# Linear attention with a mixture of experts: keys turned outside TensorE, loads and scatters in smaller pieces

## The diff under test

- The keys of every step but the first are turned without TensorE: VectorE transposes blocks of 32 x 32, a DMA stores them to DRAM (`keys_turned`), four DMAs load them back with partitions and blocks exchanged, and ScalarE copies them into the order of the chunks. The rows of the experts already go this way.
- In TensorE's list both halves of the key and value projection stand together, and the scores come later: before the query projection in a slot without experts, between the two expert pairs in a slot with them.
- In VectorE's list the new transpose and the update of the state come ahead of the decay of the scores; in expert slots that decay moves further back.
- A head's weights are loaded in five parts, one per slot, by the sync queue, whose list is now one loop over the slots.
- Rows to scatter are loaded by GpSimd, one tile ahead. Waits on the work of slots spread the scatter so that the four tiles of a group go out over three slots, four indirect DMAs at a time; the gathers of the combine are split two and two.

The diff, cut to its core:

```diff
+        kz = keep("kz", [P, BLK, CH, TB])
+        kT_by_group = keep("kT_by_group", [P, BLK, CH, TB])
+        kT = keep("kT", [P, CH, BLK, TB])
+        kz_back = kz_dram.rearrange("s (a i) b m -> s b i a m", i=TB)
...
# sync queue
+            def load_head(h, part):
+                if part == 0:
+                    sp.wait_ge(w_ready, h)
+                if part < KD:
+                    sp.dma_start(w[:, part, 0:3 * HD], wqkv[h][:, part, :]).then_inc(raw_loaded, 16)
+                if part == 2:
+                    sp.dma_start(w[:, :, 3 * HD:4 * HD], wgate[h]).then_inc(raw_loaded, 16)
...
+            def store_keys(i):
+                sp.wait_ge(kz_ready, i)
+                sp.dma_start(kz_dram[i % 2], kz[:].rearrange("p b c j -> p b (c j)")).then_inc(kz_stored, 16)
+            def load_keys(i):
+                sp.wait_ge(kz_stored, 16 * i)
+                sp.wait_ge(kT_ready, i)
+                for b in range(BLK):
+                    sp.dma_start(kT_by_group[b * TB:(b + 1) * TB, :, :, :].rearrange("p a c j -> p a (c j)"),
+                                 kz_back[i % 2, b]).then_inc(kT_loaded, 16)
...
+            for s in range(SLOTS + 1):
+                if EXPERT0 < s <= EXPERT1:
+                    pair_done(q0 - 1)
...
+                if 1 <= s < NSTEP:
+                    store_keys(s)
...
+                if EXPERT0 - 1 <= s < EXPERT1:
+                    load_rows(q0 + 4)
+                if experts:
+                    pair_done(q0)
+                if 1 <= s < NSTEP:
+                    load_keys(s)
...
# GpSimd
+            def spread(q, r):
+                s = ROUTE0 + 3 * q + 1
+                if r == 1:
+                    pool.wait_ge(tanh_done, s + 1)
+                if r == 2:
+                    pool.wait_ge(q_silu, s + 2)
+                if r == 3 and q < NSB - 1:
+                    pool.wait_ge(v_silu, s + 3)
...
                 for r in range(CH):
+                    spread(q, r)
+                    load_rows(q * CH + r + 1)
                     pool.wait_ge(row_loaded[r], 16 * (q + 1))
...
                 for k in range(TOPK):
+                    if t >= 2 and k == TOPK // 2:
+                        pool.wait_ge(q_silu, COMBINE[t - 2] + 1)
...
# ScalarE
-            def copy_kT(i):
-                act.wait_ge(kT_mm, i + 1)
-                act.copy(kT[:], bank[2][:]).then_inc(kT_ready, 1)
+            def copy_kT(j):
+                act.wait_ge(s_mm, j)
+                if j == 0:
...
+                else:
+                    act.wait_ge(kT_loaded, 16 * BLK * j)
+                    act.copy(kT[:].rearrange("p c a j -> p a c j"), kT_by_group[:]).then_inc(kT_ready, 1)
...
                     silu_kv(s, 0)
-                if projects:
                     silu_kv(s, 1)
+                if attends and not experts:
+                    copy_kT(s - 1)
...
                 if experts:
+                    copy_kT(s - 1)
                     result(q0)
...
# VectorE
+            def turn_keys(i):
+                dve.wait_ge(k_silu, i + 1)
+                dve.wait_ge(v_silu, i + 1)
+                dve.wait_ge(kz_stored, 16 * (i - 1))
+                dve.transpose(kz[:], kv[i % 2][:, :, 0:HD].rearrange("p c (b i) -> p b c i", i=TB)).then_inc(kz_ready, 1)
...
-                if attends:
-                    decay_scores(s - 1)
+                if 1 <= s < NSTEP:
+                    turn_keys(s)
+                if attends:
+                    update_state(s - 1)
                 if experts:
                     gated(q0)
-                if attends:
-                    update_state(s - 1)
+                if attends and not experts:
+                    decay_scores(s - 1)
                 if projects:
                     decay_keys(s)
...
                     add_out(s - 2, 0)
+                if experts:
+                    decay_scores(s - 1)
                 if projects:
                     decay_queries(s)
...
# TensorE
                     project_kv(s, 0)
-                if attends:
-                    scores(s - 1)
+                    project_kv(s, 1)
...
-                if projects:
-                    project_kv(s, 1)
-                if experts:
-                    gate_up(q0)
...
                     keys_values(s - 1)
+                if experts:
+                    gate_up(q0)
                 if delivers:
                     project_out(s - 2, 0)
+                if attends and not experts:
+                    scores(s - 1)
+                if projects:
+                    project_q(s)
                 if experts:
                     down(q0)
-                if projects:
-                    project_q(s)
+                    scores(s - 1)
+                    gate_up(q0 + 1)
                 if attends:
                     attend(s - 1)
-                if experts:
-                    gate_up(q0 + 1)
                 if delivers:
                     project_out(s - 2, 1)
                 if projects:
                     project_g(s)
-                    turn_keys(s)
+                if s == 0:
+                    turn_keys(0)
```

More of the change, by code:

```diff
@@ L48 @@
 assert len(COMBINE) == NT
-HEAD_BEFORE_ROWS = {2: 2, 5: 3, 7: 4}
 TB = 32
@@ L66, in lightning_moe @@
     xz_dram = nc.dram_tensor("rows_turned", [2, P, BLK, 4 * TB], F32, kind="Internal").ap()
+    kz_dram = nc.dram_tensor("keys_turned", [2, P, BLK, CH * TB], F32, kind="Internal").ap()
     part2 = nc.dram_tensor("part2", [T, D], F32, kind="Internal").ap()
@@ L176, in lightning_moe @@
         kv = [keep(f"kv{i}", [P, CH, 2 * HD]) for i in range(2)]
-        kT = keep("kT", [P, SB])
+        kz = keep("kz", [P, BLK, CH, TB])
+        kT_by_group = keep("kT_by_group", [P, BLK, CH, TB])
+        kT = keep("kT", [P, CH, BLK, TB])
         qT = keep("qT", [P, SB])
@@ L252, in lightning_moe @@
         q_mm = sem("q_mm")
+        kz_ready = sem("kz_ready")
+        kz_stored = sem("kz_stored")
+        kT_loaded = sem("kT_loaded")
         kT_mm = sem("kT_mm")
@@ L369, in _ @@
                 group(g)
-            def load_head(h):
+            def load_head(h, part):
                 w = raw[:, 0:WC].rearrange("p (k n) -> p k n", k=KD)
[L372 to L376, removed]
@@ L378, in next_head @@
-            def next_head(h):
-                sp.wait_ge(w_ready, h)
-                load_head(h)
+                if part == 0:
[4 more added lines that the diff above has]
+                    sp.dma_start(w[:, :, 3 * HD:4 * HD], wgate[h]).then_inc(raw_loaded, 16)
+                if part == 3:
+                    sp.dma_start(raw[:, WC:WC + D], wout[h]).then_inc(raw_loaded, 16)
+                    sp.dma_start(raw[:, WC + D:WC + D + 1], norm_w[h]).then_inc(raw_loaded, 16)
@@ L382, in _ @@
+                if part == 4:
+                    sp.dma_start(raw[:, WC + D + 1:], tab_dram[h]).then_inc(raw_loaded, 16)
             sp.wait_ge(tab_stored, 16)
-            load_head(0)
+            for part in range(5):
+                load_head(0, part)
             for g in range(NSB - 2, NSB):
                 group(g)
[L387 to L394, removed]
+            def store_keys(i):
+                sp.wait_ge(kz_ready, i)
+                sp.dma_start(kz_dram[i % 2], kz[:].rearrange("p b c j -> p b (c j)")).then_inc(kz_stored, 16)
@@ L408, in load_experts, with first_pairs, pair_done @@
                     sp.dma_start(wd[r][j * F:(j + 1) * F, :], at(wdown, e)).then_inc(pair_loaded[r], 16)
[L410 to L429, removed]
+            def first_pairs():
+                sp.wait_ge(routed, 1)
+                sp.wait_ge(wgt_ready, 1)
+                for q in range(2):
+                    load_experts(q)
+                for r in range(CH):
+                    sp.wait_ge(scattered[r], 16 * TOPK * NT // CH)
+                for q in range(2):
+                    load_rows(q)
+            def pair_done(q):
+                sp.wait_ge(y_mm, q + 1)
+                if q + 2 < NPAIR:
+                    load_experts(q + 2)
+                sp.wait_ge(ys_ready, q + 1)
+                sp.dma_start(slot_y_pair[q], ys[q % 2][:]).then_inc(y_stored[q % 2], 16)
             def load_part(t):
@@ L433, in load_part @@
                 sp.dma_start(xr[t % 2][:], part_tile[t]).then_inc(xr_loaded[t % 2], 16)
[L435 to L453, removed]
+            def store_part(t):
+                sp.wait_ge(summed, TOPK * (t + 1))
+                sp.dma_start(part2_tile[t], xr[t % 2][:]).then_inc(part2_stored[t % 2], 16)
+            def load_last(b):
+                if b < 2:
+                    for r in range(2):
+                        sp.wait_ge(part2_stored[r], 16 * NT // 2)
+                else:
+                    sp.wait_ge(out_stored[b % 2], 16 * (b // 2))
+                sp.dma_start(res[b % 2][:], part2_grp[b]).then_inc(res_loaded[b % 2], 16)
@@ L454, in _, with store_last @@
+            def store_last(b):
                 sp.wait_ge(final, CH * (b + 1))
```

(87 more changed lines are left out.)

## What the kernel has to compute

```python
xn = layernorm(x)
# attention, for each head, over blocks of tokens; s is the head's slope
q, k, v = split(silu(xn @ w_qkv.T))
o_inter = (q_i * q_decay) @ kv
o_intra = ((q_i @ k_i.T) * diag_decay) @ v_i
kv      = block_decay * kv + (k_i * k_decay).T @ v_i
o       = o_inter + o_intra
attn    = (sigmoid(xn @ w_gate.T) * norm_w * o * rsqrt(mean(o * o) + eps)) @ w_out.T
# experts
g       = top-4 of softmax(xn @ router_w), normalised
routed  = sum over chosen e of g_e * (silu(xn @ wg_e) * (xn @ wu_e)) @ wd_e
out     = x + attn + routed + shared_experts(xn)
```

## The kernel as it stood

| | |
|---|---|
| time, median of 3 (lowest to highest) | 1789.82 us (1789.81 to 1793.03) |
| profiled execution: time, span | 1791.69 us, 1788.9 us |
| TensorE (PE) busy | 1751.8 us, 98% of the span |
| VectorE (DVE) busy | 1228.4 us, 69% |
| ScalarE (ACT) busy | 709.8 us, 40% |
| GpSimd (POOL) busy | 585.8 us, 33% |
| mean granted TensorE clock | 0.998 of full speed |
| chain of work that ended last | PE 93%, DVE 4% |
| L944 decay of the scores, DVE | 128 times, 688 ns each |
| L958 update of the state, DVE | 448 times, 348 ns each |
| rows_turned<-xz, store | 256 KB, 2.8 us to landing (median) |
| xsT<-rows_turned, loads | 64 KB each, 2.7 us to landing (median) |

### One profiled run, no edit

How to read it: one execution, slowest core, us unless ns; L and a number is a source line. 1 busy time by engine, 2 the same in 40 slices (tenths; PEclk the granted TensorE clock), 3 DMA queues, 4 the chain that set the end, 5 groups by cost and what they waited for, 6 DMA issues and landing times.

```text
span 1788.9 us, 34315 instructions
## 1 busy us (share of the span) xinstructions
PE 1751.8 (98%) x12213; PEld 1565.2 (87%) x12213; DVE 1228.4 (69%) x2463; ACT 709.8 (40%) x1331; POOL 585.8 (33%) x794
## 2 busy tenths in 40 slices
PE   6999999999999999999999999999999999999998
PEld 5888899999888888888888888889999999999997
DVE  7888777777566665666656666667777777766566
ACT  4333333343444444444444444443434343333332
POOL 2222254544434333433334333323232323200011
PEclk9999999999999999999999999999999999999999
DMA  6665431322367676676766766623222222210013
GB/s 216 220 222 210 139 110 62 108 86 83 106 196 225 199 220 204 205 215 201 215 210 203 218 201 207 210 71 95 63 83 71 72 72 71 74 46 1 1 60 106
DMA packets 194872, 249.37 MB, mean 139 GB/s; under 512 B 27280, under 2 KB 161936, under 8 KB 194704
## 3 DMA queue, kind: packets, MB, share of 16 engines
q1 hardware_dynamic: 150032, 138.09, 26.0%
q0 software_dynamic: 32256, 83.93, 14.4%
q10 hardware_dynamic: 12416, 25.17, 3.8%
HBM read 135.92 MB, written 111.17 MB: 138 GB/s over the span
## 4 chain that ended last, share of the span: by engine, by line
PE 93%; DVE 4%; issue 2%; ACT 1%; DMA 1%; SPq 0%; POOL 0%; DVEq 0%; ACTq 0%; POOLq 0%
PE bank L1166 7%; PE bank L1146 7%; PE bank L1168 7%; PE bank L1167 7%; PE bank L1148 7%; PE bank L1147 7%; PE bank L1190 6%; PE bank L1207 6%; PE bank L1198 6%; PE bank L1210 6%; PE bank L1230 5%; PE bank L1238 3%; PE bank L1219 3%; PE bank L1221 3%; PE bank L1220 3%; PE bank L1183 3%
## 5 line engine op out<-in xcount | busy, mean ns | idle before, releaser
L520 POOL DMA_DIRECT2D xsT<-rows_turned x384 | 209.9, 553 | 331.8 <-PE bank L1230 188.9
L1166 PE MATMUL bank<-wh,xh 128*128 128x256 f32 x1024 | 311.0, 304 | 0.0
L614 ACT ACTIVATE kv<-bank 128x512 f32<-128x512 f32 x256 | 152.9, 597 | 342.2 <-PE bank L1168 342.2
L1168 PE MATMUL bank<-wh,xl 128*128 128x256 f32 x1024 | 288.6, 282 | 0.0
L1167 PE MATMUL bank<-wl,xh 128*128 128x256 f32 x1024 | 288.2, 281 | 0.0
L529 POOL DMA_INDIRECT yk<-slot_y,pos x128 | 127.5, 996 | 278.1 <-DVE xr L930 229.8
L958 DVE SCALAR_TENSOR_TENSOR state<-state,hc,bank 128x128 f32<-128x128 f32 x448 | 155.8, 348 | 85.0 <-PE bank L1198 71.4
L1166 PEld LDWEIGHTS bank<-wh,xh 128*128 128x128 f32 x1024 | 193.8, 189 | 15.9 <-issue 15.9
L1146 PE MATMUL bank<-xh,wh 128*128 128x512 f32 x512 | 207.2, 405 | 0.0
L1148 PE MATMUL bank<-xh,wl 128*128 128x512 f32 x512 | 202.4, 395 | 0.0
L1147 PE MATMUL bank<-xl,wh 128*128 128x512 f32 x512 | 201.9, 394 | 0.0
(11 more groups left out here) (162 smaller groups left out, 3637.6 us busy)
## 6 DMA issues: line engine op xcount, KB each, us to landing
slot_x<-zeros ACTq DMA_DIRECT2D x8, 3072.0 KB, 9.9
we<-wexp_in SPq DMA_DIRECT2D x192, 128.0 KB, 2.4
xs<-slot_x SPq DMA_DIRECT2D x96, 256.0 KB, 3.7
rows_turned<-xz POOLq DMA_DIRECT2D x96, 256.0 KB, 2.8
xsT<-rows_turned POOLq DMA_DIRECT2D x384, 64.0 KB, 2.7
slot_y<-ys SPq DMA_DIRECT2D x96, 256.0 KB, 2.7
wd<-wdown_in SPq DMA_DIRECT2D x192, 64.0 KB, 2.5
raw<-wqkv_in SPq DMA_DIRECT2D x16, 384.0 KB, 4.0
```

What stands on the lines that cost most here:

```text
L520: pool.dma_start(xsT[q % 2][b * TB:(b + 1) * TB, :, :, :].rearrange("p a k j -> p a (k j)"), xz_back[q % 2, b]).then_inc(xsT_loaded[q % 2] ...
L614: act.activation(kv[i % 2][:, 2 * half:2 * half + 2, :].rearrange("p c n -> p (c n)"), bank[half][:], ACT.Silu).then_inc((k_silu, v_silu)[ ...
L1166: pe.matmul(dst, lh, rh, start=(k == 0), stop=False)
L1168: mm = pe.matmul(dst, ll, rh, start=False, stop=(k == KD - 1))
```

## On the chip

Change in run time: -1.0%.

The changed kernel took 1774.55 us (median of four, 1766.69 to 1778.7) against 1791.42 us for the kernel before, run beside it on the same chip: a ratio of 0.9898, 95% interval 0.9879 to 0.9917. It is faster, by 17 us, where 45 us were forecast, and the time lies above the forecast range.

A forecast was written before the change was run, and what follows sets the result against it. TensorE was taken to bound the kernel wherever the change acts. From 1790 us, 60 saved (56 transposes, 4 switches) and 15 of waits returned (10 expert slots, 5 routing or combining) gave 1745 us, in 8 of 10 cases 1725 to 1768.

The forecast's parts named there:

- The step that failed: Sync queue and GpSimd: loads of weights and rows, and shorter scatters, lie off the path, as TensorE does not wait; no cost.
- What leaves TensorE: Four key transposes of each step but the first: 0.36 us plus 0.08 for a switch, 0.44 us times 127 steps, 56 us.
- the copy would come just in time: Before the scores: they now also wait for a copy of the keys that comes just in time; no size given.
- The switches of operand kind: Expert slots: scores, expert products and attention side by side spare one more switch in each of 48 slots, 4 us.
- the forecast of 0.2 us in these slots: Expert slots: TensorE waits an estimated 0.2 us as VectorE's work before attention barely fits, 10 us in all.
- the forecast terms: Per slot: 0.44 us from transposes leaving TensorE, 0.08 us for a switch of operand kind, 0.2 us wait in expert slots.
- The forecast of keys that come late: Scatter and expert slots: late key trips, some 1.5 us in each of 72 slots, 108 us, about 1838 us; slower overall: 0.08.

## Afterwards

### Why the prediction was wrong

The direction and the source of the gain were right, the size was not: 1745 us were forecast, in 8 of 10 cases 1725 to 1768, and 1774.55 us were measured.

**The main cause.** About half of what the change could gain was given back by the sync queue, which issues the loads one after the other. The change spreads a head's loads over five slots and puts each part in that queue behind the waits for the keys and, in expert slots, for the experts' results, so the last part, the decay tables, came late: VectorE waited for it 12 times, 32.3 us in all, and TensorE waited for VectorE. With the same five parts issued in the same five slots, but right behind the store of the keys, the kernel took 1756.8 us instead of 1774.55: the place of these loads in the queue alone cost 17.75 us, and without that cost the change gains 34 us instead of 17.

**The step that failed.** The prediction said that the loads of weights and rows lie off the path, as TensorE did not wait for them in the kernel before. That was read from a trace in which a head's loads landed some 45 us, three to four slots, before their use, and in which the queue had time to spare. The change took both away. In expert slots the queue's own waits show the second. The first line is of the kernel before, the second of the changed one: what the issue of an expert's weights (L406, L418) waited for, us in all, times, longest.

```profile
SPq L406 <- PE bank L1238: 186.1, 88, 4.6
```

```profile
SPq L418 <- PE bank L1314: 45.6, 39, 2.2
```

That wait is the spare time of the queue: it stood ready before the experts' buffers were free. It fell from 186 to 46 us over 48 slots, because a store and four loads of keys take it 0.46 + 1.83 = 2.3 us more in each slot; in the kernel that has the new queue without these five DMAs, as TensorE turns the keys again, it is 201.5 us. Little room is enough where the order is right: with a head's loads right behind the store of the keys it is 25.8 us, and TensorE waited for weights of experts once, 0.9 us. The Trainium skill, page "DMA: Bandwidth & Descriptors", section "Anatomy of one DMA — SWDGE (gpsimd) path", puts the sequencer's share of one DMA at about 50 ns; that is told of DMAs that GpSimd issues, and the rows of this queue show some 330 to 600 ns for an issue, so here the rows decide. At the same time the new order starts the second of a slot's two expert pairs 8.5 us into a slot instead of 10.1, so its weights are wanted earlier. With the whole head issued in one slot as before the change, but in the new queue, the head's loads hold up the experts' weights for 3.7 us, in one such slot these landed 11.5 us after its start, and the kernel took 1774.34 us.

**What leaves TensorE: right.** The forecast was 0.44 us for each slot. Most plain slots became 0.42 us shorter; every fourth, with three products of keys and values instead of four, 0.32, as the scores then start so early that they wait for ScalarE's copy of the keys. That the copy would come just in time was forecast. With the decay tables loaded a slot earlier, the kernel took 1799.16 us with the keys back on TensorE and 1761.28 with the keys turned outside it, so the transposes are worth 37.9 us net of what their replacement costs, not 56 us. In the second of these kernels TensorE still waited 8.2 us for late weights of experts, and the two slots ahead of the experts took 5 us longer than in the first.

**The switches of operand kind: outweighed.** 4 us were forecast from 48 expert slots, because products of one kind now stand side by side. Something was spared: the projection of keys and values, now in one piece, took 0.08 us less, and the first output projection 0.09. But the new order costs more than that: with the keys on TensorE again, expert slots took 0.17 us more each than before the change, 8 us in all. In an expert slot without a wait for the tables, on the timeline of TensorE in the changed kernel, and VectorE's decay of the scores:

```profile
693.99 0.70 PE L1314 MATMUL bank<-wd,hT 64*128 64x256 f32 x4
694.62 1.16 PE L1266 MATMUL bank<-qT,kT 128*128 128x128 f32 x8
695.62 1.06 PE L1306 MATMUL bank<-xsT,we 128*128 128x128 f32 x8
696.56 0.71 PE L1283 MATMUL bank<-sm,kv 128*128 128x128 f32 x4
```

```profile
695.82 0.69 DVE L1009 TENSOR_TENSOR sm<-bank,hc 128x512 f32<-128x512 f32 x1 [0.36 <-PE bank L1266]
```

From the scores (L1266) to the next start are 1.00 us, and from there 0.94, where both took 0.81 before. The 0.94 is a wait for VectorE, as the forecast of 0.2 us in these slots said: attention (L1283) starts 0.05 us after the decay of the scores ends, here and in 46 of the 48 expert slots. But it is not VectorE's new transpose that makes it late. VectorE is idle for 0.36 us until the scores have ended, and the same 1.00 and 0.94, with attention 0.05 us behind the decay in all 48 slots, stand in the kernel with the keys on TensorE, whose VectorE has 0.7 us less to do. One expert product between the scores and attention is too short to cover the decay. The 1.00 belongs to the place of the scores right behind the experts' second product (L1314): behind the output projection, in most plain slots, they take 0.81 us. Why that place costs 0.19 us stays open. By size the forecast was near: an expert slot without other waits gained 0.28 us, and 0.44 + 0.08 - 0.2 = 0.32 follows from the forecast terms.

**The forecast of keys that come late: it did not happen.** It was the strongest way to end slower. TensorE shows one wait of 0.3 us before the scores.

**What is left.** Between 1756.8 us, with the head's loads in a better place, and the 1745 us forecast, 12 us remain. The two slots ahead of the experts (25 and 26) hold 5 of them: they grew from 27.2 to 31.2 us where 0.8 less was due. The sync queue fetches the first rows of the experts behind the key loads of the first of the two: they landed 22.0 us after its start instead of 18.9, VectorE waits 6.1 us for them instead of 5.5, and TensorE then waits 3.9 us for the decayed scores instead of 0.6. Without the key trips these two slots took 26.0 us. Slots 0 to 24 gained 6 us where about 10 were due; the routing work falls into them, and it was not tried what holds them up.

### What to carry to other kernels

An engine that issues DMAs has a budget of time per slot like any other: before adding four small loads to it, read how long it waited in the old trace, for that is its room. When a load is moved, ask what stands ahead of it in the same queue and what that waits for; "nobody waits for it now" holds only for the place it has now. The Trainium skill, page "DMA: Bandwidth & Descriptors", section "Rules for kernel authors", says of spreading DMAs over several issuing engines that "it only saves sequencer issue time"; no run here moved a load to another engine, but that time is what ran short.

### What the runs showed of the hardware that was not expected

A wait of 3 us of TensorE can cost more than 3 us. In the kernel in which only the decay tables are loaded a slot earlier, TensorE stood idle 3.12 us before the second expert pair of slot 41. The windows ahead of the pair, from its start, and after it show the granted clock (columns: busy us and instructions of PE, PEld, DVE, ACT and POOL, then the clock, the DMA share and GB/s):

```profile
690.00:695.50 5.50, 2.72 (x17) 1.76 (x15) 3.77 (x7) 1.69 (x4) 2.54 (x5) 1.00 0.93 252
695.80:698.80 3.00, 2.96 (x14) 2.99 (x15) 0.44 (x2) 0.38 (x1) 0.35 (x1) 0.50 0.71 213
699.00:702.00 3.00, 3.00 (x18) 2.46 (x17) 1.14 (x2) 1.02 (x2) 1.63 (x4) 0.97 0.75 236
```

The clock fell to 0.50 of full speed, the level of 1.2 GHz, and the pair's eight passes took 2.04 us instead of 1.06. The slot took 18.74 us where 13.96 are usual, 4.8 us for a wait of 3.1. Not every such wait does this: in the changed kernel a wait of 1.93 us and one of 3.03 us were each followed by a clock of 0.50, while after one of 2.79 us, which ended at 828.64 us, the clock stayed at 1.00 (up to 833 us).
